# Two graph layers and an FFN on eight cores: the order of the opening, of the attention units and of the last rows is changed

## The chip, the cores and the metric

The kernel runs on the 8 cores of one Trainium2 chip. Each core works alone on 8 of the 64 graphs, with nothing exchanged between the cores. The time is device microseconds of the slowest core. Three runs of the kernel before took 439.75, 432.89 and 410.41 us (median 432.89 us); the profiled execution took 407.63 us, and the span of its slowest core, core 0, is 405.9 us. All times below are read on core 0.

## What is computed

For each graph of 128 nodes with 512 features, with `adj` of 128 x 128 as the mask:

```
h   = relu(layernorm(x))
e   = norm1(h + attention(q=h Wq, k=h Wk, v=h Wv, mask=adj^T))      # 8 heads of 64
n   = norm2(h + attention(q=h Wq2, k=e Wek, v=e Wev, mask=adj))
out = x + norm3(n + W2 gelu(W1 n))                                  # 512 -> 2048 -> 512
```

All of it is in float32. The projections and the FFN are made of three matmuls each: every operand is split into a high and a low part (`hi` is the value rounded by a cast to fp32r, `lo` the rest), and hi x hi, hi x lo and lo x hi are summed. Scores, transposes and weights times values are plain float32 matmuls.

## The kernel before, in words

A core holds two **groups** of 4 graphs, which the code numbers g = 0, 1; a group's 512 rows are the moving operand. `program_steps` writes out one list of steps, and every engine's block walks that same list and issues its own instructions of each step; so the list is the order of each engine's queue, and semaphores do the rest.

**The opening** stands ahead of the list. SyncE loads 4 row blocks of x, then 4 pieces of w_v (L505, L513), then the other weights. Per row block VectorE takes the statistics (`ln_x`), GpSimd makes the two factors in three small instructions (L594, L596, L598), ScalarE applies them (`relu_x`, L673), TensorE transposes (L971), ScalarE copies the high part out (`turn_hi`, L683) and VectorE makes the low part (`turn_lo`, L817). The weights' high parts are casts and copies, their low parts subtractions (`split_lo`: L823 on VectorE, L607 on GpSimd). Between the transposes TensorE runs matmuls of the identity (`warm`, L1019). Then it makes nine tiles of 12 matmuls each (L1002): v of graph block 0, four of q and four of k. A tile is evacuated by ScalarE (L716) or, for v and ev, by VectorE (L840). A half tile is six matmuls.

**Attention** is done in **units**: one graph, one layer, four heads, those of even or odd number. A layer of a group has 8 units; a run of units 2i and 2i+1 belongs to one graph, and I call it a pair. For a pair TensorE makes all scores at once (L1046, K = 64 rows, even heads in rows 0 to 63 of the array, odd ones in rows 64 to 127). For each unit VectorE adds the mask, takes the maximum and subtracts it (the step `shift`, L884 and L888), ScalarE takes the exponential (`exp`, L751), TensorE transposes (`pt`, L1055), ScalarE copies (L740), TensorE multiplies with the values (`av`, L1068), VectorE divides (`norm`, L896 and L902), GpSimd adds h (`add_h`, L633). When both units of a graph are done VectorE takes the statistics (`ln_row`, L797), GpSimd the factors, ScalarE applies them (`apply`, L757). In the step list a unit's exponential is followed, one unit later, by its transposes and by its values; between them TensorE makes half tiles of the projections as filler. In layer 0 a pair has three half tiles (`L0_HALVES`), in layer 1 four to six. In group 1 the FFN weights are loaded and split in between as well (`prep_hi` L773 on ScalarE, `prep_lo` L920 on VectorE).

**The FFN** runs from about 255 us to the last matmul: up tiles (L1002) and down matmuls (L1011). **The last rows**: for each of the 4 graphs of group 1 there are 12 late down matmuls, and then VectorE adds the residual (L934), takes statistics (L940, L947), subtracts the mean and multiplies by the gain (L955). GpSimd makes the reciprocal root in two instructions (L659, L661). The last step (`out`) is one instruction of VectorE (L963) for graphs 2 and 3, and for graphs 0 and 1 (`SHARED_OUTS`) a multiplication on ScalarE (L791) and an addition on GpSimd (L667). SyncE stores.

Of the kernel before, what the change touches and what calls it, by code (L numbers as in the profile page):

```python
# [30 lines left out]
P = 128  # L31
D = 512
KT = D // P
H = 8
# [24 lines left out]
LO_BY = {"pool": [(1, 2), (1, 3)]}  # L59
# [5 lines left out]
SHARED_OUTS = tuple((GROUPS - 1, b) for b in range(GB - 2))  # L65
# [6 lines left out]
FIRST_SPLITS = {1: 2, 4: 3, 6: 4, 7: 5}  # L72
L0_TILES = (("v", 1), ("q2", 0), ("v", 2), ("q2", 1), ("v", 3), ("q2", 2), ("q2", 3))
BRIDGE_TILES = (("ev", 0), ("ev", 1), ("ev", 2), ("ek", 0), ("ek", 1), ("ek", 2), ("ek", 3), ("ev", 3))
FIRST_TILES = (("v", 0),) + tuple(("q", m) for m in range(KT)) + tuple(("k", m) for m in range(KT))
TILES = ([(w, 0, m) for w, m in FIRST_TILES]
         + [(w, 0, m) for w, m in L0_TILES + BRIDGE_TILES] + [(w, 1, m) for w, m in FIRST_TILES]
         + [(w, 1, m) for w, m in L0_TILES + BRIDGE_TILES]
# [3 lines left out]
SCORE_ORDER = ((0, 0), (1, 0), (0, 1), (2, 0), (1, 1), (3, 0), (2, 1), (3, 1))  # L82
L0_HALVES = (2, 1, 2, 1, 2, 1, 2, 1)
# [6 lines left out]
def attention_steps(g):  # L90
# [38 lines left out]
    for u in range(UNITS):  # L129
# [3 lines left out]
        if u == 0:  # L133
            tiles(L0_TILES)
# [12 lines left out]
        if has_prev:  # L147
            finish(unit - 1)
        if v % 2 == 0:
# [4 lines left out]
        if v % 2 == 0:  # L154
            out.append(("h_again", run, v // 2))
        if first and u in (5, 7):
            out.append(("relu_x", (u - 5) // 2))
        out.append(("exp", unit))
# [10 lines left out]
        half(L0_HALVES[v] if layer == 0 else 2 if last else L1_HALVES[v])  # L169
# [91 lines left out]
def ffn_steps():  # L261
# [72 lines left out]
def build(nc, x, adj_by_layer, w, cols, bias_rows, n2, w1, w2, ffn_cols, ffn_rows, out):  # L334
# [10 lines left out]
    with ctx:  # L345
# [16 lines left out]
        neg_half = sb("neg_half", [P, 1])  # L362
# [4 lines left out]
        var_row, var_x = sb("var_row", [P, 1]), sb("var_x", [P, 1])  # L367
# [3 lines left out]
        var_out, rstd_out = sb("var_out", [P, 1]), sb("rstd_out", [P, 2])  # L371
# [64 lines left out]


        s_const, s_ident0, s_ident, s_ones = sem("s_const"), sem("s_ident0"), sem("s_ident"), sem("s_ones")
        s_bias_ev = sem("s_bias_ev")
# [61 lines left out]
        def _(sp):  # L501

            for b in range(GB):
                dst, landed = (x_row, s_xin) if b < 2 else (h_row, s_xfirst)
                sp.dma_start(dst[b % 2][:, :], x_v[0, b]).then_inc(landed[b % 2], 16)  # L505
            for i, kind in enumerate(W_ORDER):
# [4 lines left out]
                if i == 0:  # L511
# [656 lines left out]
```

## Time and profile before

| | |
|---|---|
| three runs | 439.75, 432.89, 410.41 us |
| profiled execution, and its span | 407.63 us, 405.9 us |
| TensorE | busy 391.9 us, 97% of the span, 2132 matmul records |
| VectorE | 234.2 us, 58% |
| ScalarE | 172.7 us, 43% |
| GpSimd | 105.4 us, 26% |

The spans of the eight cores lie between 403.9 and 405.9 us. A busy TensorE means that a matmul is in flight, not that the array is at its peak; busy matmuls overlap, so the start of one to the start of the next is the number to take. The average hides that the engines are loaded differently in each stage: VectorE is at 58% over the whole, and far above it in the attention of layer 0.

### The profile page before, as it was taken

To read this page: it belongs to the slowest core of one execution; us is meant where nothing else is said; L and a number is where in the kernel's file an instruction comes from. 1 tells how busy PE (TensorE), PEld (TensorE's weight loads), DVE (VectorE), ACT (ScalarE), POOL (GpSimd) and SP (SyncE) were. 2 spreads that over 40 slices of the span, in tenths; PEclk is the share of its full clock that TensorE was granted. 3 is DMA by queue.
4 is the path that set the end of the run, shared out by engine and by line. 5 is a ranking of instruction groups with operands and counts; after the bars stand their busy time and mean duration, and the time that the engine had idled before them with its cause. 6 is when DMAs were issued, how large, how long until landed. Compare 5 with 4: busy or idle time off the path is not lost.

```text
span 405.9 us, 6058 instructions; the slowest of 8 cores (403.9 to 405.9 us)
## 1 busy us (share of the span) xinstructions
PE 391.9 (97%) x2132; PEld 329.1 (81%) x2132; DVE 234.2 (58%) x621; ACT 172.7 (43%) x306; POOL 105.4 (26%) x157
## 2 busy tenths in 40 slices
PE   8799999999999999999999999999999999999993
PEld 8588888878888888887888888788888888888882
DVE  4626767561455478965457765763892766322166
ACT  3548456635244557766635676532420111111110
POOL 4400043221023122221002322001980128900016
PEclk9999999999999999999999999999999999999998
DMA  7996001130003143462113423323300014100002
GB/s 197 249 250 237 2 27 28 30 101 0 2 26 98 58 105 105 84 181 51 53 52 78 112 74 78 106 76 130 105 0 0 27 52 94 38 0 2 0 0 103
DMA packets 18317, 30.55 MB, mean 75 GB/s; under 512 B 2032, under 2 KB 4080, under 8 KB 18288
## 3 DMA queue, kind: packets, MB, share of 16 engines
q1 hardware_dynamic: 18288, 30.18, 26.7%
q8 instruction: 17, 0.28, 0.3%
q14 instruction: 12, 0.10, 0.1%
HBM read 27.03 MB, written 3.15 MB: 74 GB/s over the span
## 4 chain that ended last, share of the span: by engine, by line
PE 85%; DMA 4%; POOL 3%; DVE 3%; ACT 2%; issue 1%; SPq 1%; POOLq 0%; DVEq 0%
PE bank L1002 50%; PE bank L1011 19%; PE bank L1068 6%; PE bank L1046 4%; PE bank L1055 4%; DMA proj_ek<-in_w_q 3%; PE bank L971 2%; DMA x_row<-in_ffn_w 1%; ACT row L757 1%; POOL w_q_lo L607 1%; POOL row L667 1%; POOL ln_row L596 1%; POOL var_out L659 0%; SPq L513 0%; ACT w_q_hi L702 0%
## 5 line engine op out<-in xcount | busy, mean ns | idle before, releaser
L633 POOL TENSOR_TENSOR row<-row,h_row 128x256 f32<-128x256 f32 x32 | 24.0, 749 | 135.1 <-DVE row L902 135.1
L784 ACT ACTIVATE proj_k<-bank,bias_up 128x512 f32<-128x512 f32 x24 | 16.6, 690 | 79.7 <-PE bank L1002 79.7
L1002 PE MATMUL bank<-hT_hi,w_q_hi 128*128 128x512 f32 x96 | 39.6, 413 | 1.8 <-DVE w_q_lo L823 1.5
L1002 PE MATMUL bank<-hT_hi,w_q_lo 128*128 128x512 f32 x96 | 37.7, 393 | 0.0
L1002 PE MATMUL bank<-hT_lo,w_q_hi 128*128 128x512 f32 x96 | 37.4, 390 | 0.0
L927 DVE CAST act_hi<-proj_k 128x512 fp32r<-128x512 f32 x24 | 15.0, 624 | 36.5 <-PE bank L1011 36.0
L740 ACT ACTIVATE probT<-bank 128x512 f32<-128x512 f32 x32 | 19.1, 597 | 31.5 <-PE bank L1055 31.2
L884 DVE CUSTOM_DVE_ANT_0 prob<-bank,mask 128x128 f32<-128x128 f32 x128 | 29.4, 286 | 4.3 <-PE bank L1046 4.3
L751 ACT ACTIVATE prob<-prob 128x512 f32<-128x512 f32 x32 | 20.0, 625 | 23.1 <-DVE prob L888 23.1
L896 DVE RECIPROCAL recip<-bank 128x4 f32<-128x4 f32 x32 | 5.6, 176 | 36.1 <-PE bank L1068 35.9
L888 DVE TENSOR_TENSOR prob<-prob,peak 128x512 f32<-128x512 f32 x32 | 23.6, 738 | 1.1
L659 POOL TENSOR_SCALAR var_out<-mv_out 128x1 f32<-128x1 f32 x8 | 5.1, 638 | 69.3 <-DVE mv_out L947 69.3
L1002 PEld LDWEIGHTS bank<-hT_hi,w_q_hi 128*128 128x128 f32 x96 | 18.1, 188 | 6.1 <-issue 1.9
L929 DVE TENSOR_TENSOR act_lo<-proj_k,act_hi 128x512 fp32r<-128x512 f32 x24 | 22.4, 935 | 0.8
L1002 PEld LDWEIGHTS bank<-hT_hi,w_q_lo 128*128 128x128 f32 x96 | 18.0, 188 | 4.1
L1055 PE MATMUL bank<-ident,prob 128*128 128x128 f32 x128 | 20.1, 280 | 0.9 <-ACT prob L751 0.9
L1002 PEld LDWEIGHTS bank<-hT_lo,w_q_hi 128*128 128x128 f32 x96 | 18.1, 189 | 3.1
L1002 PE MATMUL bank<-hT_hi,w_k_hi 128*128 128x512 f32 x48 | 19.4, 403 | 0.0
L1002 PE MATMUL bank<-hT_hi,w_k_lo 128*128 128x512 f32 x48 | 18.9, 393 | 0.0
L1002 PE MATMUL bank<-hT_lo,w_k_hi 128*128 128x512 f32 x48 | 18.7, 390 | 0.0
L1068 PEld LDWEIGHTS bank<-val_ev,probT 128*128 128x128 f32 x128 | 16.8, 191 | 1.3
L1068 PEld LDWEIGHTS bank<-val_v,probT 128*128 128x128 f32 x128 | 16.8, 191 | 1.3
(192 smaller groups left out, 1047.8 us busy)
## 6 DMA issues: line engine op xcount, KB each, us to landing
x_row<-in_ffn_w SPq DMA_DIRECT2D x32, 256.0 KB, 2.9
h_row<-in_x SPq DMA_DIRECT2D x18, 256.0 KB, 2.8
val_v<-in_x SPq DMA_DIRECT2D x8, 256.0 KB, 3.4
x_row<-in_x SPq DMA_DIRECT2D x6, 256.0 KB, 3.6
proj_q<-in_w_v SPq DMA_DIRECT2D x4, 256.0 KB, 6.8
proj_ek<-in_w_q SPq DMA_DIRECT2D x1, 1024.0 KB, 11.7
val_ev<-in_w_k SPq DMA_DIRECT2D x1, 1024.0 KB, 16.6
proj_q<-in_w_q SPq DMA_DIRECT2D x1, 1024.0 KB, 17.1
```

The lines of the kernel that those rows point to most:

```text
L633: nc.gpsimd.tensor_tensor(dst, dst, parity_heads(h_row[b % 2][:, :], par), ALU.add).then_inc(s_add, 1)
L740: nc.scalar.activation(probT[:, :], ps_probT[:, :], ACT.Copy).then_inc(s_pt_evac, 1)
L751: nc.scalar.activation(prob[unit % 2][:, :], prob[unit % 2][:, :], ACT.Exp, scale=SCALE).then_inc(s_exp, 1)
L784: nc.scalar.activation(act_f(f), ps_tile[n % 2][:, :], ACT.Gelu, bias=bias_up[:, t:t + 1]).then_inc(s_gelu, 1)
L884: masked = nc.vector.tensor_tensor_reduce(dst[:, j, :], src[:, j, :], mask[layer][:, v // 2, :], 1.0, LOWEST, ALU.add, ALU.max, peak[:, un ...
L888: nc.vector.tensor_tensor(dst, dst, peak[:, unit % 2, :].unsqueeze(2).broadcast_to([P, HU, P]), ALU.subtract).then_inc(s_shift, 1)
L929: nc.vector.tensor_tensor(lo, act_f(f), hi.bitcast(F32), ALU.subtract).then_inc(s_act, 1)
L1002: last = nc.tensor.matmul(ps_tile[n % 2][:, :], lhsT, rhs, start=(k == 0 and i == 0), stop=(k == KT - 1 and i == 2))
L1011: mm = nc.tensor.matmul(ps_down[b][:, :], a[:, b * P:(b + 1) * P], c[t], start=(start and i == 0), stop=(stop and i == 2))
L1046: mm = nc.tensor.matmul(ps_scores[par][:, j * P:(j + 1) * P], q[half, j, b * P:(b + 1) * P], k[half, j, b * P:(b + 1) * P], start=True, st ...
L1055: last = nc.tensor.transpose(ps_probT[:, j * P:(j + 1) * P], prob[unit % 2][:, j * P:(j + 1) * P], ident[:, :])
L1068: last = nc.tensor.matmul(ps_av[par][:, j * HV:(j + 1) * HV], probT[:, j * P:(j + 1) * P], (val_ev if layer else val_v)[:, b, 2 * j + par, ...
```

## The change

In the **opening** the loads come as x0, x1, w0, x2, w1, x3, w2, w3 (`FIRST_LOADS`). TensorE makes three tiles of v instead of one ahead of q and k, in pieces of three matmuls (`open_unit`), in between the transposes (`OPEN_UNITS`); the third tile uses another bank. Eight warming matmuls of the identity are dropped. VectorE's and ScalarE's opening steps are put in another order, and the low part of the fourth piece of w_v goes from VectorE to GpSimd.

In the **layers**, group 0's layer 0 has eight half tiles (2, 0, 1, 1, 1, 1, 1, 1) where it had twelve, because two tiles of v are made before. In all layers `shift` of both units of a graph stands in the first unit's place; the scores of the next graph are issued in the second unit, right behind the transposes, and not after its values; `exp` stands ahead of `apply`. The eight score matmuls of a pair alternate strictly between even and odd heads.

In the **last rows** of group 1 ScalarE takes a root (L947's variance plus eps) and VectorE its reciprocal, in place of GpSimd's two instructions; graph 2's `out` is shared as well, and `centre` comes ahead of `out`.

```diff
-LO_BY = {"pool": [(1, 2), (1, 3)]}
+LO_BY = {"pool": [(0, 3), (1, 2), (1, 3)]}
-SHARED_OUTS = tuple((GROUPS - 1, b) for b in range(GB - 2))
+SHARED_OUTS = tuple((GROUPS - 1, b) for b in range(GB - 1))
+FIRST_LOADS = (("x", 0), ("x", 1), ("w", 0), ("x", 2), ("w", 1), ("x", 3), ("w", 2), ("w", 3))
+OPEN_UNITS = ((0, 0), (0, 1), (1, 0), ("turn", 2), (1, 1), (0, 2), (1, 2), ("turn", 3), (0, 3), (1, 3),
+              ) + tuple((b, k) for b in range(2, OPEN_V) for k in range(KT))
-SCORE_ORDER = ((0, 0), (1, 0), (0, 1), (2, 0), (1, 1), (3, 0), (2, 1), (3, 1))
-L0_HALVES = (2, 1, 2, 1, 2, 1, 2, 1)
+SCORE_ORDER = tuple((j, par) for j in range(HU) for par in range(2))
+L0_HALVES = ((2, 0, 1, 1, 1, 1, 1, 1), (2, 1, 2, 1, 2, 1, 2, 1))
...
+        if v == 0:
+            out.append(("scores", unit))
         if v % 2 == 0:
-            out.append(("scores", unit))
-        out.append(("shift", unit))
+            out.extend([("shift", unit), ("shift", unit + 1)])
...
         if has_prev:
             finish(unit - 1)
+        if v:
+            out.append(("exp", unit))
...
+        if v in (1, 3, 5):
+            out.append(("scores", unit + 1))
...
     for b in range(GB):
-        out.extend([("late_down", b), ("add_res", 1, b), ("stats", 1, b), ("moments", 1, b)])
-        if b:
-            out.append(("out", 1, b - 1))
-        out.append(("centre", 1, b))
-    out.append(("out", 1, GB - 1))
+        out.extend([("late_down", b), ("add_res", 1, b), ("stats", 1, b), ("moments", 1, b), ("centre", 1, b),
+                    ("invert", 1, b), ("out", 1, b)])
...
-            for b in range(GB):
+            relu_x(0, 0)
+            for b in range(1, GB):
+                turn_hi("h", 0, b - 1)
                 relu_x(b, b, x_row if b < 2 else h_row)
-                if b:
-                    turn_hi("h", 0, b - 1)
...
+                elif step[0] == "moments" and step[1] == 1:
+                    n = GB + step[2]
+                    act.wait_ge(s_mv_out, n + 1)
+                    if step[2] == 0:
+                        act.wait_ge(s_ident, 1)
+                    act.wait_ge(s_rstd_out, n - 1)
+                    nc.scalar.activation(std_out[:, n % 2:n % 2 + 1], mv_out[:, n % 2, 1:2], ACT.Sqrt,
+                                         bias=eps[:, :]).then_inc(s_std_out, 1)
...
-            for b in range(GB):
-                ln_x(b, b, s_xin if b < 2 else s_xfirst, 16, x_row if b < 2 else h_row)
+            ln_x(0, 0, s_xin, 16)
+            ln_x(1, 1, s_xin, 16)
             split_first(0)
+            turn_lo("h", 0, 0)
+            ln_x(2, 2, s_xfirst, 16, h_row)
             split_first(1)
-            turn_lo("h", 0, 0)
+            turn_lo("h", 0, 1)
+            ln_x(3, 3, s_xfirst, 16, h_row)
             split_first(2)
-            turn_lo("h", 0, 1)
             turn_lo("h", 0, 2)
-            split_first(3)
             turn_lo("h", 0, 3)
...
+                elif step[0] == "invert":
+                    g, b = step[1:]
+                    dve.wait_ge(s_std_out, b + 1)
+                    if b >= 2:
+                        dve.wait_ge(s_scaled, b - 1)
+                    nc.vector.reciprocal(rstd_out[:, b % 2:b % 2 + 1], std_out[:, b % 2:b % 2 + 1]).then_inc(s_rstd_out, 1)
...
+            def open_unit(b, k):
+                pe.wait_ge(s_turn_lo[("h", 0)], b + 1)
+                wait_lo(pe, 0, k)
+                for i, (a, c) in enumerate(((0, 0), (0, 1), (1, 0))):
+                    last = nc.tensor.matmul(tile_bank(b)[:, :], hT[a][:, k, b * P:(b + 1) * P], (w_hi, w_lo)[c]["v"][:, k, :],
+                                            start=(k == 0 and i == 0), stop=(k == KT - 1 and i == 2))
...
             warm(WARM_UPS)
-            for b in range(GB):
+            for b in range(2):
                 pe.wait_ge(s_relu, b + 1)
-                turn(("h", 0), b, (x_row if b < 2 else h_row)[b % 2])
-                if b < GB - 1:
-                    warm(WARM_BETWEEN)
-            for n in range(len(FIRST_TILES)):
+                turn(("h", 0), b, x_row[b])
+                warm(WARM_BETWEEN)
+            for b, k in OPEN_UNITS:
...
```

## Rows read from the trace of the kernel before

**Rows 1.** The page, busy time: engine, busy us, share, instructions.

```profile
PE 391.9 (97%) x2132; PEld 329.1 (81%) x2132; DVE 234.2 (58%) x621; ACT 172.7 (43%) x306; POOL 105.4 (26%) x157
```

**Rows 2.** Waits of TensorE, whole span: waiting line <- releaser: us, times, longest.

```profile
PE bank L1002 <- DVE w_q_lo L823: 1.5, 1, 1.5
...
PE bank L1055 <- ACT prob L751: 0.9, 2, 0.6
```

**Rows 3.** The chain that ended last, in order of time: start, us, what.

```profile
271.55 2.72 PE bank L1002 x12
```

**Rows 4.** Busy time by stretch, 10 to 20 us: engines, granted clock, DMA share, GB/s.

```profile
10.00:20.00 10.00, 7.44 (x40) 5.55 (x38) 6.89 (x12) 5.42 (x10) 4.81 (x6) 1.00 0.99 253
```

**Rows 5.** Instructions in time, TensorE, opening: start, us, line, tiles, [idle before].

```profile
1.55 6.07 PE L1019 MATMUL bank<-ident 128*128 128x128 f32 x28 [1.55 <-POOL ident L588]
...
17.72 0.47 PE L1002 MATMUL bank<-hT_hi,w_q_hi 128*128 128x512 f32 x1 [1.46 <-DVE w_q_lo L823]
...
21.43 0.40 PE L1002 MATMUL bank<-hT_hi,w_q_hi 128*128 128x512 f32 x1
```

**Rows 6.** Instructions in time, VectorE, opening: the third row block.

```profile
6.89 0.69 DVE L797 BATCH_NORM_STATS2 st_x<-h_row 128x6 f32<-128x512 f32 x1 [1.65 <-DMA h_row<-in_x]
```

**Rows 7.** Instructions in time, ScalarE and GpSimd, opening.

```profile
8.09 0.60 ACT L683 ACTIVATE hT_hi<-bank 128x512 fp32r<-128x512 f32 x1
...
10.34 0.99 POOL L596 TENSOR_TENSOR ln_next<-var_x,neg_half 128x1 f32<-128x1 f32 x1
...
11.92 1.12 POOL L614 CAST w_v_hi<-proj_q 128x512 fp32r<-128x512 f32 x1
17.98 2.60 POOL L607 TENSOR_TENSOR w_q_lo<-proj_ek,w_q_hi 128x512 fp32r<-128x512 f32 x2 [4.93 <-ACT w_q_hi L702]
```

**Rows 8.** Busy time by stretch: one pair of group 0's layer 0, one of group 1's.

```profile
47.73:55.77 8.04, 8.04 (x59) 7.09 (x59) 5.51 (x25) 3.67 (x7) 2.53 (x5) 1.00 0.00 0
...
165.69:174.00 8.31, 8.31 (x64) 7.44 (x63) 7.96 (x29) 5.90 (x12) 2.50 (x5) 1.00 0.45 91
```

**Rows 9.** Instructions in time, all engines, one unit of group 0's layer 0.

```profile
60.23 1.00 PE L1068 MATMUL bank<-val_v,probT 128*128 128x65 f32 x8
...
61.27 0.18 DVE L896 RECIPROCAL recip<-bank 128x4 f32<-128x4 f32 x1 [1.34 <-PE bank L1068]
...
61.83 0.28 DVE L884 CUSTOM_DVE_ANT_0 prob<-bank,mask 128x128 f32<-128x128 f32 x1
...
62.00 0.74 POOL L633 TENSOR_TENSOR row<-row,h_row 128x256 f32<-128x256 f32 x1 [0.59 <-DVE row L902]
...
63.51 0.63 ACT L751 ACTIVATE prob<-prob 128x512 f32<-128x512 f32 x1 [0.50 <-DVE prob L888]
```

**Rows 10.** Instructions in time, TensorE: the scores of one pair, what follows.

```profile
55.77 1.26 PE L1046 MATMUL bank<-proj_k,proj_q 64*128 64x128 f32 x16
...
56.96 0.66 PE L1055 MATMUL bank<-ident,prob 128*128 128x128 f32 x4
```

**Rows 11.** Busy time by stretch, the score matmuls alone: two slices of 0.1 us.

```profile
56.16:56.26 0.10, 0.10 (x5) 0.10 (x5) 1.00 0.42 164
56.26:56.37 0.11, 0.11 (x6) 0.11 (x6) 1.00 0.94 354
```

**Rows 12.** Instructions in time, VectorE and GpSimd, the last graph's rows.

```profile
400.48 0.18 DVE L947 BATCH_NORM_AGGREGATE mv_out<-st_out 128x2 f32<-128x6 f32 x1 [0.20 <-DVE st_out L940]
...
401.53 0.93 POOL L661 TENSOR_TENSOR rstd_out<-var_out,neg_half 128x1 f32<-128x1 f32 x1
...
402.55 0.75 DVE L963 SCALAR_TENSOR_TENSOR row<-row,rstd_out,val_v 128x512 f32<-128x512 f32 x1 [0.52 <-DVE row L955]
```

**Rows 13.** Instructions in time, ScalarE: a short activation, and a table load.

```profile
14.06 0.20 ACT L720 ACTIVATE ln_cur<-ln_next 128x8 f32<-128x8 f32 x1
...
244.94 1.28 ACT L780 ACT_TABLE_LOAD   x1
246.23 0.63 ACT L780 ACTIVATE proj_k<-proj_k 128x512 f32<-128x512 f32 x1
```

More of the change, by code:

```diff
@@ L133, in attention_steps @@
         if u == 0:
-            tiles(L0_TILES)
+            tiles(L0_TILES[g])
         if u == LAYER_UNITS:
@@ L155, in attention_steps @@
             out.append(("h_again", run, v // 2))
+        if v == 0:
+            out.append(("exp", unit))
         if first and u in (5, 7):
             out.append(("relu_x", (u - 5) // 2))
-        out.append(("exp", unit))
         if v in (3, 5, 7):
@@ L168, in attention_steps @@
             out.append(("ln_x", (u - 2) // 2))
-        half(L0_HALVES[v] if layer == 0 else 2 if last else L1_HALVES[v])
+        if v in (1, 3, 5):
+            out.append(("scores", unit + 1))
+        half(L0_HALVES[g][v] if layer == 0 else 2 if last else L1_HALVES[v])
         if last:
@@ L501, in _ @@
         def _(sp):
-            for b in range(GB):
-                dst, landed = (x_row, s_xin) if b < 2 else (h_row, s_xfirst)
-                sp.dma_start(dst[b % 2][:, :], x_v[0, b]).then_inc(landed[b % 2], 16)
+            first_pieces = w["v"].rearrange("(k p) n -> p k n", p=P)
+            for what, i in FIRST_LOADS:
+                if what == "x":
+                    dst, landed = (x_row, s_xin) if i < 2 else (h_row, s_xfirst)
+                    sp.dma_start(dst[i % 2][:, :], x_v[0, i]).then_inc(landed[i % 2], 16)
+                else:
+                    sp.dma_start(stage_of["v"][:, i, :], first_pieces[:, i, :]).then_inc(s_first[i], 16)
             for i, kind in enumerate(W_ORDER):
@@ L510, in _ @@
                 pieces = w[kind].rearrange("(k p) n -> p k n", p=P)
-                if i == 0:
-                    for k in range(KT):
-                        sp.dma_start(stage_of[kind][:, k, :], pieces[:, k, :]).then_inc(s_first[k], 16)
-                else:
+                if i > 0:
                     sp.dma_start(stage_of[kind], pieces).then_inc(s_stage[i % 3], 16)
@@ L649, in _ @@
                     nc.gpsimd.tensor_tensor(x_res[b], x_res[b], shift3[:, :], ALU.add).then_inc(s_xb, 1)
-                elif step[0] == "moments":
+                elif step[0] == "moments" and step[1] == 0:
                     g, b = step[1:]
@@ L730, in _ @@
             act.wait_ge(s_const, 32)
-            for n in range(len(FIRST_TILES)):
+            for n in range(len(OPEN_TILES)):
                 evac(n)
@@ L864, in _ @@
                     dve.wait_ge(s_const, 32)
-                    evac(TILE_NO[("v", 0, 0)])
+                    for b in range(OPEN_V):
+                        evac(TILE_NO[("v", 0, b)])
                 elif (i, k) == (3, 3):
@@ L1021, in _ @@
             warm(WARM_UPS)
-            for b in range(GB):
+            for b in range(2):
                 pe.wait_ge(s_relu, b + 1)
-                turn(("h", 0), b, (x_row if b < 2 else h_row)[b % 2])
-                if b < GB - 1:
-                    warm(WARM_BETWEEN)
-            for n in range(len(FIRST_TILES)):
+                turn(("h", 0), b, x_row[b])
+                warm(WARM_BETWEEN)
+            for b, k in OPEN_UNITS:
+                if b == "turn":
+                    pe.wait_ge(s_relu, k + 1)
+                    turn(("h", 0), k, h_row[k % 2])
+                else:
+                    open_unit(b, k)
+            for n in range(OPEN_V, len(OPEN_TILES)):
                 half_tile(n, 0)
```

39 lines of the change are left out of this document (22 added, 17 removed).

## The prediction, made before the changed kernel ran

> **What bounds the kernel.** First the page's busy times [rows 1]: TensorE is busy for 97% of the span. It is the bound, and its work can't be made less by much, so a change gains only where it stands still, warms or waits. Next its waits [rows 2]: 1.5 us before the first q tile and 0.9 us twice for an exponential; nothing else above 1.6 us. The chain of waits says what filler is worth: a tile of 12 matmuls takes 2.72 us [rows 3], so a matmul 0.227 us and a half tile 1.36. The stretch from 10 to 20 us is the one with real holes: 7.4 of 10 us busy, and part of it warming [rows 4]. Last the stretches of the attention, because that is where the change takes filler away: a pair of group 0's layer 0 takes 8.04 us with VectorE at 5.5, a pair of group 1's 8.31 with VectorE at 7.96 [rows 8]. The averages of rows 1 (58%) hide that VectorE is full there.
>
> **1. The opening.** Before, the first q tile starts at 17.72 us, held by w_q, and the next follows at 21.43 [rows 5]. Two more tiles of v are now made before it: 24 matmuls, 5.44 us, no longer due in layer 0. What does it cost here? The number and size of loads ahead of w_q are the same, so w_q lands as before. The third row block used to reach VectorE at 6.89 us, straight from its load [rows 6]; the first piece of w_v now takes that slot, and x2 and x3 come one and two slots later. ScalarE's second relu now stands behind `turn_hi` at 8.09 [rows 7]. VectorE splits piece 0, makes a low part, takes x2's statistics, splits piece 1, makes a low part, takes x3's: by durations of 0.4 to 0.9 each, x3's are ready near 12.8. GpSimd's three factor instructions then take 1.6 to 2.0 us (the middle one 0.99, the next work at 11.92 [rows 7]): 14.6. Behind them stand its cast of piece 3, 1.12, and now also the subtraction, 1.30 by the pair that took 2.60 [rows 7]: 17.1. TensorE's six last units of three matmuls wait for that: 17.1 + 6 x 0.68 = 21.2, and the first q tile ends at 23.9 in place of 21.43. **-5.44 + 2.5 = -2.9 us.** Bounds: -4.1, if TensorE's matmuls and not GpSimd set the end; -1.4, if each GpSimd step is as slow as its slowest here. w_k, w_ek and w_ev are split behind q and k tiles and move with them.
>
> **2. Layer 0 of group 0.** A pair now has two half tiles and 8.04 - 1.36 = 6.7 us of TensorE work. Two things don't shrink. First a loop. `norm` of the first unit stands ahead of the next pair's `shift` on VectorE. From the start of `av` (60.23) to the reciprocal 1.04 us, to the next mask 0.56, to the exponential 1.68, which takes 0.63 [rows 9]; then TensorE does transposes, scores, a half tile, 0.4 + 1.2 + 1.4, before the next `av`. Sum 7.0, so at least 0.3 us of each pair is a wait. Second VectorE's own queue. Before, `shift` of the second unit stood between `norm` and `ln_row` and hid GpSimd's addition. Now VectorE waits for it: norm, 0.74 for the addition [rows 9] and two hand-offs, about 1.0 us once in a pair. Twice 1.57 for `shift`, twice 0.56 for `norm`, 0.89 for `ln_row`, 0.9 for `ln_x`, 0.6 for a v tile and 1.0 of that wait are 7.6 us in the second pair, 7.0 and 7.3 in the others. So waits of 0.4, 1.0, 0.4 and 0.5 us: **+2.3 us.** Bounds: 0, if VectorE's early start in the first pair (it has no `norm` of an earlier unit) carries; +5.5, all that the moved tiles gave.
>
> **3. Scores.** The 16 products run in two halves of the array, and take 1.19 us to the next kind [rows 10]. The slice at 56.16 has five matmuls in flight and the next one six [rows 11]: one of nine steps of about 0.11 us is used by one half only. Strict alternation fills it: 16 pairs x 0.11 = 1.7. Against that the scores now stand between transposes and a half tile, where the array is switched at both ends: from the starts of matmuls I take 0.05 us for each of 12 pairs, 0.6. **-1.1 us**, bounds -1.7 and +0.6.
>
> **4. Layer 0 of group 1.** Here a pair keeps three half tiles, so the loop of 7.0 us is covered. But VectorE is at 7.96 of 8.31 us [rows 8], and the wait for the addition comes on top; `prep_lo` (0.6) hides most of it. Some 0.35 us for three pairs: **+1.0 us**, bounds 0 and +2.5.
>
> **5. Layer 1.** Both 0.9 us waits for an exponential [rows 2] are in group 1's layer 1, where ScalarE does `apply` and `h_again` first and VectorE a `prep_lo` that waits for a weight. Both are now behind: **-0.8 us**, bounds -1.2 and 0. Scores sooner costs nothing here, since four half tiles cover the loop. SyncE's loads keep their order.
>
> **6. The last rows.** Of the last graph the statistics end at 400.66, GpSimd's power ends at 402.46, `out` starts at 402.55 [rows 12]. Now: root on ScalarE, 0.2 us by the nearest small activation [rows 13], hidden behind `centre`, which moves ahead by 0.6; reciprocal 0.15, `out`: start at 401.7, 0.85 sooner. ScalarE needs another table, a load of 1.28 us [rows 13]. If it is done while ScalarE is idle after the last gelu, it is free; if it stands behind the wait for the first statistics, VectorE's next addition is late by 0.8, and its queue of 2.66 us per graph against TensorE's 2.72 hardly catches up. I take the middle, **-0.4 us**, bounds -0.9 and 0.
> In the trace the gelu starts 1.29 us after its load began [rows 13], so nothing but the load lies between them.
>
> **Sum.** -2.9 + 2.3 - 1.1 + 1.0 - 0.8 - 0.4 = -1.9 us. Against the profiled execution's 407.63 that is 405.7; I say **406 us**. The median of the runs shown, 432.89, is 25 us higher and their fastest 410.41; I forecast at the level of the profiled execution, since all durations are its own, and leave the 2.8 us up to the fastest run in the upper bound.
>
> **Rivals.**
> *All covers hold.* VectorE's head start carries through layer 0, the table load is free: -4.1 - 1.1 - 0.8 - 0.9 = -6.9, 400.7 us. For it: VectorE stands at only 5.5 of 8.04 us in the pair of rows 8. Against it: the loop of part 2 doesn't depend on load. Chance 0.25.
> *VectorE becomes the bound (slower than before).* The place is layer 0 of both groups; the mechanism is the wait of `ln_row` for GpSimd's addition in a full queue. It decides once VectorE's queue for a pair passes 6.7 us in group 0 and 8.3 in group 1. Price: if the 1.0 us is paid in full in all seven later pairs, and the loop in four, 7.0 + 1.2; with an opening of -1.4 and 3 as before, +5.7: 413 us. For it: 7.96 of 8.31. Against: TensorE showed no wait at all in those pairs before. Chance 0.17.
> *The array's clock falls in the opening.* The first 28 warm matmuls took 6.07 us, 0.22 each [rows 5], twice the 0.11 of a score step [rows 11]; that is the lower of the two levels, 1.2 and 2.4 GHz, and the warming ends it. Eight warm matmuls are gone and TensorE now waits in pieces. If it fell back, 36 matmuls would take 0.43 and not 0.23: +7 us, 413 us. Against it: the wait of 1.5 us at 17.7 with a granted clock of 1.00 [rows 4, 5]. Chance 0.04.
> The Trainium skill (TensorE: Matmul & The Clock Gate, "HAM oscillation — how this bites in real kernels") tells of waits for transfers after which matmuls start at the low clock again. Before the last rows the trace shows no hole that did this.
> *The switch of ScalarE's table is dearer.* The root's table load stands behind the wait for the first statistics, and the switch costs a second load's length, 1.28 us more than the load [rows 13]. VectorE's next addition is then late by 0.8 + 1.28 = 2.1 us, less the 0.85 saved: +1.2 in place of -0.4, and 407.3 us. Against it: the gelu right behind its load [rows 13]. Chance 0.05.
> The Trainium skill (ScalarE: Activation LUTs, "What ACT_TABLE_LOAD costs") gives the load about 1.28 us and a drain 1.38 more, 2.66 for every switch; the row of the gelu does not bear the drain out.
> *Strict alternation changes nothing.* Part 3 is then +0.6, and the sum -0.2: 407.4 us. Chance 0.1.
> The forecast's own case has 0.39.
>
> **Range and chances.** 400 to 413 us: the first two rivals at its ends, parts of both outside. What a measurement can tell from no change is about 2%, 8 us: faster than 399.5 needs nearly every lower bound at once, 0.08; slower than 415.8 nearly every upper one, 0.06; within 2% 0.86.
>
> **What would show it.** The first q tile ends near 24 us, k's last matmul near 43 (right), not 21.4 or later than 25. TensorE's waits show some 2 us for `exp` (L751) or `pt` in group 0's layer 0, between 44 and 72 us; VectorE waits for L633. Score groups last 1.08 us. The waits before L1055 beyond 220 us are gone. The last store is issued 0.1 to 0.9 us sooner against the last matmul. The prediction is wrong if layer 0 of group 0 has no waits (then 401 us) or if VectorE's waits for L633 appear as TensorE's in group 1 too (then 410 and more).

## The result, and the profile after

The changed kernel takes 407.7 us (median of 12 runs, 407.20 to 408.22); the kernel before 409.64 (median of 12). Three runs of the kernel before, at 432.89 to 439.75 us, fell in a slower state of the chip; without them its median is 408.98, and the ratio leaves them out. The ratio is 0.9955, interval 0.9938 to 0.9972: 1.8 us faster (1.3 by the two medians), which is "no change" by the 2% bound but not by this interval. The profiled execution took 408.18 us. A difference "by the ratios" below is always a difference of such ratios, times 408 us.

The cores do not agree, so the list of cores comes first. Span and mean granted TensorE clock, the profiled run of the changed kernel:

```profile
core 0: 403.5 us, clock 0.996
...
core 3: 403.1 us, clock 0.998
core 4: 406.1 us, clock 0.992
core 5: 404.5 us, clock 0.994
core 6: 405.0 us, clock 0.994
```

Five cores end between 403.0 and 404.4 us; 4, 5 and 6 end later at a lower clock, and core 4 sets the time. What they have that core 0 lacks is one stretch. Busy time by stretch (engines, granted clock, DMA share, GB/s), core 0, then core 4:

```profile
61.80:65.20 3.40, 3.40 (x31) 3.01 (x28) 1.60 (x5) 2.63 (x5) 1.74 (x4) 1.00 0.03 7
```

```profile
61.80:65.20 3.40, 3.40 (x21) 2.94 (x20) 1.59 (x6) 2.52 (x5) 1.75 (x4) 0.50 0.02 7
```

TensorE is busy all through, with 21 matmuls instead of 31: the granted clock is at the lower of its two levels, 1.2 GHz, for 3.4 us. The Trainium skill (TensorE: Matmul & The Clock Gate, "HAM oscillation — how this bites in real kernels") tells of waits for transfers after which matmuls run at the low clock; the trace agrees in kind, but here the wait is for an exponential. Waits of TensorE, core 0 (us, times, longest):

```profile
PE bank L1100 <- ACT prob L763: 1.8, 2, 1.5
...
PE bank L1001 <- ACT x_row L685: 1.1, 2, 0.6
...
PE bank L1042 <- POOL w_v_lo L622: 0.5, 1, 0.5
PE bank L1113 <- ACT probT L752: 0.5, 2, 0.3
```

The wait of 1.5 us for w_q [rows 2] is gone, and one of 1.5 us for the softmax has come in group 0's layer 0. The instructions in time show where it is from. Core 0, unit 3 to unit 4 (start, us, engine, line, tiles, [idle before <- releaser]), VectorE, then GpSimd, then ScalarE and TensorE:

```profile
53.11 0.69 DVE L818 BATCH_NORM_STATS2 st_x<-x_row 128x6 f32<-128x512 f32 x1
...
54.18 0.42 DVE L925 TENSOR_TENSOR row<-bank,recip 128x256 f32<-128x256 f32 x1
56.27 0.69 DVE L818 BATCH_NORM_STATS2 st_row<-row 128x6 f32<-128x512 f32 x1 [1.67 <-POOL row L648]
...
58.29 0.28 DVE L907 CUSTOM_DVE_ANT_0 prob<-bank,mask 128x128 f32<-128x128 f32 x1
...
54.24 0.22 POOL L609 TENSOR_SCALAR variances<-mv_x 128x1 f32<-128x1 f32 x1 [3.37 <-DVE mv_x L820]
54.55 0.57 POOL L611 TENSOR_TENSOR ln_next<-variances,neg_half 128x1 f32<-128x1 f32 x1
55.29 0.27 POOL L613 TENSOR_SCALAR ln_next<-mv_x,ln_next 128x1 f32<-128x1 f32 x1 [0.18 <-POOL ln_next L611]
55.51 0.72 POOL L648 TENSOR_TENSOR row<-row,h_row 128x256 f32<-128x256 f32 x1
...
59.99 0.63 ACT L763 ACTIVATE prob<-prob 128x512 f32<-128x512 f32 x1 [2.41 <-DVE prob L911]
...
60.68 0.66 PE L1100 MATMUL bank<-ident,prob 128*128 128x128 f32 x4 [1.49 <-ACT prob L763]
```

VectorE's `norm` ends at 54.6, and GpSimd's addition could start then. It starts at 55.51, since the three factor instructions of `ln_x` stand ahead of it. VectorE's `ln_row` waits 1.67 us for the addition: 0.9 us of that are the factors, the rest the addition itself. `norm` was late too, as the statistics of `ln_x` (53.11 to 54.08) stand ahead of it on VectorE. Behind `ln_row` stand a v tile, the next `norm` and the next pair's `shift`, and behind that the exponential and the transposes.

In the opening, the scores and the last rows the trace shows what the change was made for. Core 0, GpSimd and TensorE ahead of the first q tile:

```profile
14.36 0.61 POOL L629 CAST w_v_hi<-proj_q 128x512 fp32r<-128x512 f32 x1
15.06 1.27 POOL L622 TENSOR_TENSOR w_v_lo<-proj_q,w_v_hi 128x512 fp32r<-128x512 f32 x1
...
16.48 0.47 PE L1042 MATMUL bank<-w_v_hi,hT_hi 128*128 128x512 f32 x1 [0.50 <-POOL w_v_lo L622]
...
20.66 0.39 PE L1032 MATMUL bank<-hT_hi,w_q_hi 128*128 128x512 f32 x1
```

The low part of GpSimd's piece ends at 16.3, TensorE waits 0.50 us for it, then runs through the v units into the first q tile at 20.66. Core 0, TensorE, the scores of one pair and the half tile behind them, against [rows 10]:

```profile
52.92 1.16 PE L1091 MATMUL bank<-proj_k,proj_q 64*128 64x128 f32 x16
54.01 0.50 PE L1032 MATMUL bank<-w_v_hi,hT_hi 128*128 128x512 f32 x1
```

1.09 us to the next kind, not 1.19. Core 0, ScalarE, TensorE and VectorE at the end, against [rows 12]:

```profile
386.86 1.28 ACT L806 ACT_TABLE_LOAD   x1
390.92 0.29 ACT L806 ACTIVATE std_out<-mv_out,eps 128x1 f32<-128x1 f32 x1 [2.78 <-DVE mv_out L970]
...
396.84 0.39 PE L1051 MATMUL bank<-w_end_hi,hT_lo 128*128 128x512 f32 x1
...
399.11 0.29 ACT L806 ACTIVATE std_out<-mv_out,eps 128x1 f32<-128x1 f32 x1 [0.92 <-DVE mv_out L970]
...
400.24 0.75 DVE L993 SCALAR_TENSOR_TENSOR row<-row,rstd_out,val_v 128x512 f32<-128x512 f32 x1
```

The table load is taken right behind the last gelu, 4 us before the first root, and costs nothing.

**By stretches.** The starts of the first scores of each layer and of the last matmul (`L1051` in the changed kernel) give each core the length of five stretches. The table has the median over the eight cores of each profiled run, column by column, so the five do not add up exactly to the last column. Of the experiments, those that the argument needs:

| kernel | to first scores | layer 0, group 0 | layer 1, group 0 | layer 0, group 1 | to the last matmul | last matmul |
|---|---|---|---|---|---|---|
| before | 39.54 | 61.25 | 39.25 | 62.70 | 194.60 | 397.58 |
| after | 42.69 | 58.34 | 38.94 | 62.75 | 193.93 | 397.30 |
| e1 ln_x late | 42.63 | 56.88 | 38.94 | 62.66 | 193.91 | 395.04 |
| e3 old order of units | 42.56 | 57.49 | 38.81 | 62.27 | 194.07 | 395.21 |
| e5 opening alone | 42.93 | 58.05 | 39.24 | 62.70 | 194.49 | 397.44 |
| e12 scores alone | 39.63 | 60.68 | 38.78 | 62.27 | 193.96 | 395.30 |
| e10 new order in one stretch | 42.59 | 56.90 | 38.81 | 62.27 | 193.79 | 394.27 |

In the changed kernel three cores are longer in layer 0 of group 0 (4 to 6, where the clock fell: 59.6 to 59.7 us), and three in layer 0 of group 1 (0, 2 and 4: 63.24, 63.80, 63.52; the other five 62.64 to 62.84). Before and in e3, e5, e10 and e12 all eight cores agree there within 0.04 us.

### The profile page after: what moved, and what is told of

Its sections match the earlier page's. It is cut to its first block and busy times, and to the rows that moved or that the text cites. A ratio compares the mean times of both kernels' runs of the same rounds, so it can differ in the third digit from the quotient of the medians.

```text
span 406.1 us, 6053 instructions; the slowest of 8 cores (403.0 to 406.1 us)
## 1 busy us (share of the span) xinstructions
PE 392.2 (97%) x2124; PEld 326.8 (80%) x2124; DVE 233.1 (57%) x623; ACT 174.4 (43%) x312; POOL 105.1 (26%) x152
## 3 DMA queue, kind: packets, MB, share of 16 engines
HBM read 27.03 MB, written 3.15 MB: 74 GB/s over the span
## 5 line engine op out<-in xcount | busy, mean ns | idle before, releaser
L648 POOL TENSOR_TENSOR row<-row,h_row 128x256 f32<-128x256 f32 x32 | 25.2, 787 | 136.3 <-DVE row L925 136.3
L1100 PEld LDWEIGHTS bank<-ident,prob 128*128 128x128 f32 x128 | 15.2, 150 | 3.0 <-ACT prob L763 2.1
```

What stands on the lines that cost most here:

```text
L648: nc.gpsimd.tensor_tensor(dst, dst, parity_heads(h_row[b % 2][:, :], par), ALU.add).then_inc(s_add, 1)
L1100: last = nc.tensor.transpose(ps_probT[:, j * P:(j + 1) * P], prob[unit % 2][:, j * P:(j + 1) * P], ident[:, :])
```

## The experiments

Each group ran on one chip beside the kernel before: e1 to e4 at 408.2 us (its median), e5 to e8 at 408.8, e9 to e11 at 407.98, e12 at 408.25. "Median core" is the median span over cores and runs.

**e1: ln_x late.** In the order of units:

```
-        if first and u in (2, 4):
-            out.append(("ln_x", (u - 2) // 2))
         half(...)
...
             values(unit - 1)
+        if first and u in (2, 4):
+            out.append(("ln_x", (u - 2) // 2))
```

> One edit to the changed kernel: the steps ln_x of group 0's layer 0 (statistics of the next group's rows) stand behind the values of the same unit, not ahead of them. My theory: the wait of 1.5 us before the transposes of unit 4 comes from GpSimd's queue: its three factor instructions of ln_x (1.3 us) stand ahead of the addition of h, ln_row waits for that addition 1.7 us, and norm, shift and the exponential stand behind it. Moved, ln_x fills VectorE's wait instead: both waits before L1100 fall from 1.8 to under 0.5 us in all, a core with full clock takes 402.1 us and not 403.5, and the low clock near 62 us is gone from all cores, so the time goes from 407.7 to about 405 us. Rival: the loop norm, shift, exponential, transposes, scores, half tile, values (7.0 us by my count) sets the pace in any case; then the waits fall by 0.3 us at most and the time stays within 0.5 us of 407.7.

404.51 us, ratio 0.9907 [0.9885, 0.9929]; no core shows the low clock in the middle of the run. Waits of VectorE between 44 and 72 us (in the changed kernel this line reads 4.2, 3, 1.7) and of TensorE in the whole run, core 0:

```profile
DVE st_row L818 <- POOL row L648: 0.8, 1, 0.8
```

```profile
PE bank L1100 <- ACT prob L763: 0.6, 2, 0.3
```

VectorE's 1.67 us wait and TensorE's 1.49 us wait go together, and 2.0 us with them by the two ratios (0.9955 and 0.9907): 1.5 in the stretch itself (58.34 to 56.88). The other 0.5 is not located; that the clock no longer falls is a candidate. The edit moves `ln_x` on VectorE and on GpSimd at once: the addition no longer stands behind the factors, and VectorE takes the statistics of `ln_x` while GpSimd adds. So the experiment shows that the place of `ln_x` was the cause, and not how much of it each engine's queue had.

**e2: TensorE kept busy in the wait.** Six identity matmuls into a spare bank before the transposes of unit 4; ln_x early as in the change.

```
+        if u == 5 and first:
+            out.append(("warm", STALL_WARMS))
```

> One edit to the changed kernel: TensorE runs six matmuls of the identity (1.3 us of matmuls that nobody reads) where it would wait, ahead of the transposes of unit 4. My theory: the wait of 1.5 us is what makes the granted clock fall to half for 3.4 us near 62 us on three to five cores of an execution; those cores end 1.5 to 2.5 us later and one of them is always the slowest. With the wait filled, no core shows the low clock, all spans are 403 to 403.8 us, the time is about 406.2 us, though no work was saved. Rival: the low clock has another cause than this wait, some cores still show it and the time stays at 407.7 us or above.

407.28 us, ratio 0.997 [0.9953, 0.9987]. At 62 us no core falls to the low clock any more, though the work around the wait is the same. The mean clocks of all runs say it more firmly than one trace: a mean of 0.993 or less, which no profiled core has without a fall in the middle, stands on 19 of 96 cores of the changed kernel (in 10 of 12 runs) and on 12 of 96 in e4, which has the same wait; in e2 on 1 of 96, in e1, e3, e7, e9, e10 and e11 on none, and on 1 to 3 cores in each of e5, e6, e8 and e12. So it was the wait that let it fall. But the 406.2 I expected did not come, and by the ratios e2 (0.997) is not faster than the changed kernel (0.9955): what the falls cost the time of the chip is not shown. In 8 of the 12 runs the slowest core of e2 has a mean clock of 0.995 or more. In the profiled run core 2 is the slowest: ScalarE waits there 4.33 us for a piece of the FFN weights, TensorE waits behind it in group 1's layer 1, and a stretch at the low clock follows:

```profile
PE bank L1116 <- ACT probT L755: 2.0, 2, 1.7
...
221.03 0.63 ACT L788 ACTIVATE w_q_hi<-x_row 128x512 fp32r<-128x512 f32 x1 [4.33 <-DMA x_row<-in_ffn_w]
...
218.00:223.00 5.00, 3.27 (x18) 2.50 (x17) 1.29 (x2) 1.97 (x4) 0.14 (x1) 0.99 0.58 129
222.90:226.30 3.40, 3.40 (x13) 2.92 (x13) 2.87 (x16) 1.85 (x4) 1.75 (x4) 0.50 0.36 80
```

On core 7 a wait of 1.6 us at the same place was followed by no fall. A wait makes a fall possible, not certain.

**e3: the old order of units**, all else as in the change.

```
-        if v % 2 == 0:
-            out.extend([("shift", unit), ("shift", unit + 1)])
+        if v % 2 == 0:
+            out.append(("scores", unit))
+        out.append(("shift", unit))
```

with `exp` behind `apply` again, and no scores in the second unit.

> The changed kernel with the order of the units as before (shift of each unit in its own place, scores after the values, exp behind apply), and all else kept: opening, eight half tiles, alternating scores, last rows. My theory: the new order costs more in layer 0 (2.9 us of waits in group 0, 0.9 in group 1) than it gives in layer 1 (0.5). In the old order unit 1 has no filler and waits some 0.6 us for the copy before its values, and the rest is covered, so the time is 1 to 3 us below 407.7. Rival: the new order is what lets eight half tiles do; without it group 0's layer 0 waits 3 us or more, and the time is 409 us or above.

404.81 us, ratio 0.9911 [0.989, 0.9933]. The rest of the change is worth 3.6 us, and the new order of units, as made, costs 1.8 of them (0.9955 against 0.9911).

**e4: the old order of scores** in the changed kernel.

```
-SCORE_ORDER = tuple((j, par) for j in range(HU) for par in range(2))
+SCORE_ORDER = ((0, 0), (1, 0), (0, 1), (2, 0), (1, 1), (3, 0), (2, 1), (3, 1))
```

> The changed kernel with the old order of the eight score matmuls of a pair. My theory: each of 16 groups of scores takes one step of 0.1 us more (first to last start 0.99 and not 0.89 us), all of it on TensorE's path: 1.6 us more, 409.3 us. Rival: where TensorE waits right behind them (layer 0) the step is hidden, and only the eight groups of layer 1 pay: 0.8 us, 408.5.

408.23 us, ratio 0.9989 [0.9974, 1.0003], so alternation is worth some 1.4 us within the change. The interval only just misses that of the changed kernel; e12 measures it better. In this run's trace the clock falls on core 2, at the place where it fell in the changed kernel.

**e5: the opening alone.** e3 with the scores and the last rows undone: the kernel before with three v tiles first and eight halves.

> The kernel before with only the opening of the change (loads of x and w_v in turn, three v tiles first, eight halves in group 0's layer 0); order of units, order of scores and last rows as before. My theory: the opening starts the first scores of the slowest kind of core 2.0 us later and takes 5.44 us of work from layer 0, and in the old order of units the waits for it are small (0.7 to 1.0 us together, as in the run with the old units), so this gives -2.5 us against before, some 405.7 on this chip; score groups 0.99 us from first to last start. The sum of what is left out, alternating scores (-1.3) and last rows (-0.8), then closes the 4.6 us between before and the last run with the old units, which is -3.4 against before. Rival: the opening alone is worth the whole 3.4 us and the other two parts nothing: 404.8.

407.43 us, ratio 0.9963 [0.9945, 0.9981]: 1.5 us less, where I said 2.5. The table says why. By the median core little is gained: the first scores are 3.39 us later, layer 0 is 3.20 shorter, and not 5.44. The gain of the time is that of the slowest core. In the trace of before, w_q landed late on three cores (first q tile at 17.2 to 17.7 us, 16.3 to 16.7 on the others), and the changed opening covers that (20.7 to 21.3 on all). The median core's span falls from 405.3 to 404.8, the slowest core's from 406.65 to 405.3 (medians over runs).

**e6: e1 with the last rows undone** (root and power by GpSimd, `centre` behind `out`).

> ln_x behind the values as in the first run, and the last rows undone (root and power by GpSimd, centre behind out). No clock dip here, so the price of the last rows is seen bare. My theory: 0.8 us slower than with ln_x late alone, 405.3 us; from the last matmul to the end of the span 7.5 us in place of 6.7. Rival (the recorded forecast, table load half hidden): 0.4 us slower, 404.9.

406.16 us, ratio 0.9929 [0.9905, 0.9954], against 0.9907 for e1: 0.9 us, as expected. In the trace of core 5 the last matmul starts at 396.48 and `out` at 400.58, 4.10 us, as before (4.11); in the changed kernel 3.40. By the traces the last rows are worth 0.7 us.

**e7 and e8: the old order of units with ln_x late**, e7 in layer 0 only, e8 throughout.

> Order of units as before in layer 0 of both groups, the new one in layer 1, ln_x behind the values. If what the new order costs sits in layer 0 alone, where halves are few, and layer 1 gains its 0.5 us, this is the best of both: 404.2 us, no wait over 0.6 us in layer 0, and waits on exp in layer 1 of at most 0.3. Rival: the new order is worth nothing in layer 1 either, since VectorE and ScalarE lie behind cast pieces there on some cores: 404.8, as with the old order throughout.

> Order of units as before throughout, ln_x behind the values. In the old order the second shift stands between norm and ln_row, so GpSimd's ln_x factors ahead of the addition should matter little: my theory is the same time as with the old order and ln_x early, 404.8 us (within 0.4), with waits on prob at most 0.3 us shorter. Rival: the 1.5 us of waits on prob left in that run are GpSimd's queue too; then they go and it is 403.6.

405.75 us, 0.9919 [0.9888, 0.9949], and 406.11 us, 0.9929 [0.9902, 0.9956]. Neither beats e3 (0.9911); the intervals overlap widely. By the starts of scores layer 0 of group 0 takes 58.2 us in both, 0.7 more than in e3. With the old order, ln_x late does harm: my "same time" was wrong for that stretch. VectorE's queue shows why. Core 1 of e3, then of e8, the statistics of `ln_x` and the next unit's `shift`:

```profile
51.89 0.69 DVE L812 BATCH_NORM_STATS2 st_x<-x_row 128x6 f32<-128x512 f32 x1
...
53.70 0.28 DVE L901 CUSTOM_DVE_ANT_0 prob<-bank,mask 128x128 f32<-128x128 f32 x1
```

```profile
53.83 0.69 DVE L812 BATCH_NORM_STATS2 st_x<-x_row 128x6 f32<-128x512 f32 x1
...
54.76 0.29 DVE L901 CUSTOM_DVE_ANT_0 prob<-bank,mask 128x128 f32<-128x128 f32 x1
```

In e3 `ln_x` lies where VectorE would wait for the values; in e8 it lies ahead of the second unit's `shift`, which starts about 1 us later, and TensorE's wait for that exponential is 0.9 us in place of 0.4. In the new order both `shift` are done by then. And layer 1 gained nothing by the new order (e7 and e8: 38.94 and 38.78 in group 0, 194.00 and 193.78 from group 1's to the last matmul): the rival of e7 held there.

**e9: two v tiles first**, ln_x late.

```
-OPEN_V = 3
+OPEN_V = 2
-L0_HALVES = ((2, 0, 1, 1, 1, 1, 1, 1), ...
+L0_HALVES = ((2, 1, 1, 1, 1, 2, 1, 1), ...
```

The tile v2 stands in group 0's `L0_TILES` again.

> ln_x behind the values as in the first run, and two v tiles first instead of three; v2 goes back to group 0's layer 0, which has ten half tiles (2,1,1,1,1,2,1,1). Medians over the cores of the runs so far: before, the first q tile starts at 16.7 us and the first scores at 39.5; with three v tiles first 20.8 and 42.7, so of 5.44 us of tiles 3.2 are paid in the opening, and of the 2.2 gained 1.5 (with ln_x late) to 2.9 go again as waits in layer 0. My theory: a tile taken from the opening saves 2.3 to 2.7 us there, since the array is nearly always busy before the first q tile, and in layer 0 two halves more cost 2.72 but end 0.7 us of waits: 0.4 to 0.8 us faster than with ln_x late alone; scores start near 40.3, layer 1 near 99. Rival: on the cores where w_q lands late (before: 17.2 to 17.7 us on three cores) the opening does not get shorter and the two halves are paid in full: these cores 1 us slower, and the time with them.

406.69 us, ratio 0.9961 [0.9944, 0.9977], 2.2 us slower than e1: wrong. The first scores come at 41.36, only 1.3 us sooner than with three tiles. TensorE, core 0, opening:

```profile
16.76 0.47 PE L1042 MATMUL bank<-w_v_hi,hT_hi 128*128 128x512 f32 x1 [0.49 <-POOL w_v_lo L622]
19.50 0.50 PE L1032 MATMUL bank<-hT_hi,w_q_hi 128*128 128x512 f32 x1 [1.11 <-DVE val_v L861]
```

The v tiles can't end before GpSimd's last low part at 16.3; and then the first q tile waits for VectorE to empty its bank, which the third v tile had covered. The third tile fills a hole: it costs 1.3 us, and without it layer 0 is 3.3 us longer (60.22 against 56.88), 0.6 more than the tile's own 2.72. My theory had a tile save 2.3 to 2.7 us in the opening; that term was wrong.

**e10 and e11: the new order in one stretch.** e10 is e1 with the new order of units in group 0's layer 0 alone; e11 is that with two v tiles first.

> Three v tiles first, ln_x behind the values, the new order of units in group 0's layer 0 alone and the old one elsewhere. By the medians of the score starts: the first stretch as in the first run (layer 1 from 99.5 us), group 0's layer 1 and group 1's layer 0 as with the old order (38.8 and 62.3 us, against 38.9 and 62.8 with the new), the rest 194.0: last matmul 0.5 us earlier than with ln_x late alone, 0.5 us faster. Rival: the differences by stretch do not add, as what is late in one queue is made up in the next: the same time as with ln_x late alone, within 0.2 us.

> Both of the two before: two v tiles first and the new order in group 0's layer 0 alone. Parts of different stretches, so my theory is that they add: 1.0 us faster than ln_x late alone, about 4.5 to 5 us less than the kernel before, the fastest so far. Rival: as for the two parts; if w_q's late cores decide, it is no faster than with ln_x late alone.

e10: 404.17 us, ratio 0.9907 [0.9884, 0.993], the lowest time of all, in four runs. By the ratio it is not told from e1, so the time does not rule out the rival. By the traces its last matmul is 0.8 us earlier, 0.4 of it in group 1's layer 0 and 0.13 in group 0's layer 1. e11: 406.12 us, ratio 0.9954 [0.9942, 0.9967]: wrong, slower for the reason of e9.

**e12: the scores alone**, one line changed in the kernel before.

> The kernel before with the alternating order of the score matmuls alone. My theory, from the differences between the earlier runs: each of 16 score groups starts its last matmul 0.1 us sooner (0.89 us from first to last start, 0.99 before), and no other engine is late for it, so the last matmul of the median core comes 1.6 us earlier and the time is 1.6 us less (ratio 0.996); the gaps between score starts inside a layer shrink by 0.1 us each. Rival (the recorded price, with 0.05 us lost at each switch of the array): 1.1 us less. Second rival: part of it returns as waits for the exponential, since TensorE asks for it 0.1 us sooner: under 0.8 us less.

406.32 us, ratio 0.9953 [0.9934, 0.9972]: as much as the whole change, and the forecast of 1.6 us holds (1.9 by the ratio). Core 0, TensorE:

```profile
47.61 1.16 PE L1046 MATMUL bank<-proj_k,proj_q 64*128 64x128 f32 x16
48.70 0.66 PE L1055 MATMUL bank<-ident,prob 128*128 128x128 f32 x4
```

1.09 us, and 1.19 before [rows 10]: the switch to transposes costs the same in both. The last matmul of the median core is 2.28 us earlier: 1.6 are the 16 groups, and the first group gains another 0.1, as it shrinks from 1.29 to 1.07 us. The rest is within what single cores differ by (their last matmuls start between 393.8 and 396.3 us).

## Why the prediction was right or wrong

The time was inside the range, and the difference was forecast well: 405.7 against 407.63, -1.9; measured -1.8 by the ratio, -1.3 by the medians. The level was missed by 1.7 us (406 said, 407.7 measured), since 407.63 was one of the shortest executions of the kernel before, whose median is 408.98. That the difference agrees is in part chance. I gave the scores and the last rows too little, and layer 1 a gain that was not there; the order of units cost more than I gave it. The parts, each measured by itself, add up. Taken against before, by the span of the median core, the opening is -0.5 (e5), the scores -1.7 (e12), the last rows -0.75 (e1 against e6): -2.95, and the kernel with all three and the old order (e3) has -2.85. By the ratios the three make -4.3 and e3 -3.6, which their intervals allow. By the ratios e3 is 3.6 us less than before and the changed kernel 1.8, so +1.8 us is left for the order of units.

**1. The opening: -2.9 predicted.** Core 0 against core 0 the first scores are 1.94 us later for 5.44 us of tiles: -3.5. The median core: 3.15 later, -2.3. Both are within the bounds; what I missed is that they are two numbers. I took the landing of w_q from the slowest core's trace, the one with most to gain. The chain itself was right, and its tail came sooner: GpSimd's subtraction ended at 16.3 (predicted 17.1), as its cast took 0.61 us and not the 1.12 of [rows 7], and the first q tile started at 20.66 (21.2) and ended near 23.4, not 23.9.

**2. Layer 0 of group 0: +2.3 predicted.** The median core is 58.34 us; before without the four halves it would be 55.81, and alternation takes another 0.4, so the waits are +2.9. The waits of some 2 us for `exp` or `pt` are there. Two things were wrong. First, the reason: I gave 1.0 us to `ln_row`'s wait for the addition, the addition and two hand-offs. In the pairs without `ln_x` that was near (0.84 us on core 0). In the two with it the wait was 1.67 and 1.66, as I had counted `ln_x` in VectorE's queue alone and did not ask what stands ahead of the addition on GpSimd. e1 takes both waits away and 1.5 us go; the term I had costed as unavoidable was mostly not. Second, most of the cost is not the new order's at all: the opening alone, with the old order, has 58.05, that is +2.2. There a unit has one half where it had one or two, and that by itself opens waits. With `ln_x` late the new order is 0.6 us shorter here than the old one (56.88 against 57.49 in e3).

**3. Scores: -1.1 predicted, -1.6 to -2.3 measured** (e12: the 16 groups at 0.1 us, and the last matmul of the median core). The step of 0.11 us a pair was right. The 0.05 us a pair for switching the array is a cost of the new place, which e12 does not have. Group 0's layer 1, where TensorE has no wait above 0.25 us in either order, bears its size out: 38.94 us in the new place and 38.78 to 38.81 in the old one, for three groups. It belongs to the order of units. The score groups took 1.09 us to the next kind (I said 1.08).

**4. Layer 0 of group 1: +1.0 predicted.** The right comparison is with the scores already alternating: 62.27 us on every core of e3 and e12. In the changed kernel five cores have 62.64 to 62.84, +0.4 to +0.6, and cores 0, 2 and 4 have +1.0, +1.5 and +1.3. The traces show where the larger part is from. VectorE on core 2 and on core 1, then TensorE on core 2:

```profile
164.43 0.69 DVE L943 TENSOR_TENSOR w_k_lo<-x_row,w_k_hi 128x512 fp32r<-128x512 f32 x1 [2.05 <-ACT w_k_hi L785]
```

```profile
162.75 0.88 DVE L943 TENSOR_TENSOR w_k_lo<-x_row,w_k_hi 128x512 fp32r<-128x512 f32 x1 [0.48 <-ACT w_k_hi L785]
```

```profile
164.93 1.11 PE L1113 MATMUL bank<-val_v,probT 128*128 128x65 f32 x8 [0.49 <-ACT probT L752]
...
172.71 1.08 PE L1113 MATMUL bank<-val_v,probT 128*128 128x65 f32 x8 [0.34 <-DVE val_v L861]
```

On core 2 ScalarE first waits 1.46 us for `h_row` to be loaded again, so its high part of an FFN weight is late. VectorE's `prep_lo` waits for that part, and `ln_row`, `norm`, `shift` and the v tile queue behind it. On cores 0, 2, 4 and 6 this wait is 1.51, 2.05, 1.77 and 1.10 us and the stretch 0.6, 1.2, 0.9 and 0.2 us longer than on the others, where it is 0.5 to 0.7; in the old order (before, e3, e12) VectorE waits there on no core. So a full VectorE queue did reach TensorE, as I had said, but through `prep_lo`, which I had down as what hides the addition, and only on some cores. Of the +0.4 on every core 0.15 is the switching of part 3; the rest is not followed. The rival's "no wait at all in those pairs" passed over the 0.8 us before a transpose near 185 us, which both kernels have.

**5. Layer 1: -0.8 predicted, about 0 measured.** The waits beyond 220 us are gone from core 0 of the changed kernel, as I said they would be; on cores 2 and 4 to 7 TensorE waits 0.3 to 0.65 us for `probT` there instead. The time is not gone: group 1's stretch is 193.93 in the changed kernel and 193.96 with the scores alone, and group 0's layer 1 is 0.15 longer. I had also read the row wrongly. [Rows 2] says 0.9 us in two waits together; I wrote "0.9 us twice" and "both 0.9 us waits", so my lower bound of -1.2 was more than the row holds, and -0.8 nearly all of it.

**6. The last rows: -0.4 predicted, -0.7 measured.** The "middle" between a hidden and an exposed table load was no case that could happen; the load was hidden, and the better bound of -0.9 was nearly reached. I put the root at 0.2 us, it took 0.29, and it is followed by a reciprocal that waits for `centre` to end. The Trainium skill (ScalarE: Activation LUTs, "What ACT_TABLE_LOAD costs") prices a switch at 2.66 us, drain included. The trace of the changed kernel shows a load of 1.28 us right behind the gelu, and since ScalarE then idles until the first statistics, it can't show whether a drain lies in that time; the switch before the gelu [rows 13] took 1.29 us in all.

**The rivals.** *All covers hold*: no, the waits of layer 0 came. *VectorE becomes the bound*: its waits for the addition came (11 on core 0, 10.5 us together), but TensorE waited over 1 us for it in one pair, not in seven. *The array's clock falls in the opening*: it did not; on core 0 the identity matmuls start 0.21 us apart up to 4.8 us and 0.11 after that, and from there to 60 us the granted clock is 1.00. But the clock did fall, 40 us later, behind the wait that this change made. I had searched for it only where the matmuls were thin, and wrote that nothing ahead of the last rows had done this; that was so for the kernel before, which had no wait of 1.5 us in the attention. *Table switch dearer*: no. *Alternation nothing*: refuted, it is the largest gain.

**Where the gain went.** The slowest core decides. In the runs of the changed kernel the fastest core took 402.85 us, the median core 404.20 and the slowest 405.60 (medians over 12 runs); in e1 401.05, 401.75 and 402.60. The difference of the last and the first falls from 2.75 to 1.55 us when the wait goes. It is not the wait's alone: the kernel before, which has no such wait, has 2.55 beside e1. In the profiled run layer 0 of group 0 takes 59.6 to 59.7 us on cores 4 to 6 and 58.3 on the others: the fall costs 1.3 us. So in this stretch the wait cost every core 1.5 us and some of them 1.3 more; how much of the 1.3 reaches the time e2 leaves open. In all 12 runs the slowest core had a mean clock of 0.994 or less; in the six of e1 no core was below 0.995. A mean of 0.994 alone says little (core 6 of the profiled run of before has it with no fall in the middle). The runs of the kernel before beside e1 have 0.993 or less on 5 of 176 cores, so it is not free of falls; where they lie only a trace would tell, and the one shown of before has none in the middle.

What stays open: why some cores' clock falls behind the same wait and others' not, and what that costs the time; some 0.25 us of the new order in group 1's layer 0; where layer 1 loses what its waits give back; and why the loads of `h_row` and of the FFN weights come late on some cores.

## What to carry to other kernels

When a step is moved so that one engine now waits for another, read the waited-for engine's queue too: the wait for a 0.7 us addition was 1.7, because three small instructions stood ahead of it, and moving their step won 2.0 us, more than the whole change had. Price each part by itself before the sum is believed: one reordered line gave as much as the whole change, and the large parts cancelled. On eight cores compare stretch by stretch and core by core: a wait of 1.5 us that all cores have cost three of them 1.3 us more through the clock, and a load that came late on three others cost them 0.6 to 1.2 us in another stretch.

## What the runs showed of the hardware

- The granted clock fell to 0.50 for 3.4 us on three of eight cores at the same point, behind a wait of 1.5 us in a stretch where TensorE had been busy 14.90 of 16 us (core 0, 44 to 60 us, a core that didn't fall). With the wait filled by six small matmuls (e2), or taken away (e1), no core fell there. In the opening, with waits of 0.5 and 0.6 us, none did.
- Sixteen matmuls of 64 rows, strictly alternating between the two halves of the array, start their last 0.89 us after their first, against 0.99 in the order before, where some neighbours share a half.
- The same GpSimd cast of 128x512 took 1.12 us before [rows 7] and 0.61 after; the power of one column 0.99 us in the opening and 0.57 in layer 0. One row's duration on that engine is a bound and not a price. During the first VectorE worked without a gap, during the second it stood idle part of the time; whether that is the cause no run tests.
